# Feed-forward weights rounded in the front, bias added on GpSimd, full-height down product

**Profile.** The page is one execution under the profiler, slowest core; times in us unless marked ns, Lnnn a source line. Parts: engine busy times, 40 slices in busy tenths (PEclk is TensorE's granted clock), DMA queues, the critical chain, the costliest instruction groups (busy, mean ns, idle before and its releaser), DMA issues. The chain is left out here.

```text
span 1304.2 us, 42767 instructions
## 1 busy us (share of the span) xinstructions
PE 1238.7 (95%) x18686; PEld 749.5 (57%) x18686; DVE 1137.9 (87%) x2186; ACT 710.2 (54%) x949; POOL 315.6 (24%) x372
## 2 busy tenths in 40 slices
PE   7998799999999999999999999999889999999998
PEld 4554256655655655656655555555346666666665
DVE  5787999999999999999999989999759888888884
ACT  2442066766767767767767767776632323233232
POOL 3553011021021021021021022012214333333332
PEclk9999899999999999999999999999779999999999
DMA  6789242143133133133133034001001111111100
GB/s 180 229 243 189 88 72 51 28 72 59 29 70 62 27 69 63 27 68 65 25 72 62 22 66 69 17 9 37 14 26 41 41 37 37 41 41 41 37 25 21
DMA packets 94360, 80.57 MB, mean 62 GB/s; under 512 B 37594, under 2 KB 82780, under 8 KB 94174
## 3 DMA queue, kind: packets, MB, share of 16 engines
q1 hardware_dynamic: 91002, 74.70, 25.3%
q10 hardware_dynamic: 3172, 3.15, 0.9%
HBM read 51.72 MB, written 26.08 MB: 60 GB/s over the span
## 5 line engine op out<-in xcount | busy, mean ns | idle before, releaser
L990 DVE TENSOR_REDUCE part_max<-banks 128x1 f32<-128x512 f32 (+3 forms) x1120 | 697.1, 669 | 43.1 <-PE banks L925 22.9
L1091 ACT ACTIVATE probs<-banks 128x1024 f32<-128x1024 f32 (+3 forms) x640 | 542.2, 895 | 247.5 <-PE banks L949 246.6
L920 PE MATMUL banks<-k_in,q_in 96*32 96x512 bf16 (+3 forms) x5120 | 445.0, 352 | 24.0 <-DVE part_max L990 20.2
L949 PE MATMUL banks<-q_in,k_in 99*32 99x512 bf16 (+3 forms) x5120 | 350.5, 351 | 2.4 <-DMA q_in<-neg_rows_dram 1.8
L902 PE MATMUL banks<-probs,v_in 128*32 128x256 f32 (+2 forms) x4608 | 340.8, 370 | 6.5 <-POOL probs L1135 6.0
L920 PEld LDWEIGHTS banks<-k_in,q_in 96*32 96x32 bf16 x5120 | 148.2, 95 | 145.5 <-DVE part_max L990 62.8
L949 PEld LDWEIGHTS banks<-q_in,k_in 99*32 99x32 bf16 x5120 | 137.5, 97 | 93.6 <-ACT probs L1091 8.3
L902 PEld LDWEIGHTS banks<-probs,v_in 128*32 128x32 f32 x4608 | 135.6, 110 | 88.0 <-POOL probs L1135 12.8
L1135 POOL TENSOR_SCALAR_AFFINE_SELECT probs<-probs 128x512 f32<-128x512 f32 x128 | 83.5, 652 | 411.0 <-ACT probs L1091 411.0
L1435 PE MATMUL banks<-spare,hqT 128*128 128x352 f32 x512 | 162.1, 470 | 2.1 <-ACT hqT L1420 2.1
L1435 PEld LDWEIGHTS banks<-spare,hqT 128*128 128x128 f32 x512 | 95.7, 192 | 61.0 <-issue 11.3
(11 more groups left out here) (124 smaller groups left out, 1001.8 us busy)
## 6 DMA issues: line engine op xcount, KB each, us to landing
q_in<-q_parts SPq DMA_DIRECT2D x48, 192.0 KB, 4.5
k_in<-k_parts SPq DMA_DIRECT2D x48, 192.0 KB, 5.0
q_parts<-spare SPq DMA_DIRECT2D x16, 384.0 KB, 5.4
k_parts<-spare SPq DMA_DIRECT2D x16, 384.0 KB, 6.0
v_rows<-spare SPq DMA_DIRECT2D x8, 512.0 KB, 6.9
v_stage<-v_rows SPq DMA_DIRECT2D x8, 512.0 KB, 4.3
inv_rep<-inverse_sums SPq DMA_DIRECT2D x128, 32.0 KB, 2.1
y_cols<-o_sb SPq DMA_DIRECT2D x128, 32.0 KB, 1.7
```

The source lines that it names most:

```text
L920: mm = pe.matmul(banks[c:c + STRIP, bank, at:at + keys], q_in[0:KR, first + i, q0 + c:q0 + c + STRIP], k_in[0:KR, first + i, j * GT:j * GT ...
L949: mm = pe.matmul(sT[c:c + STRIP, h, lo:GT], k_in[:, buf * QUAD + h, kt * P + c:kt * P + c + STRIP], q_in[:, buf * QUAD + h, qb * GT + lo:( ...
L990: dve.reduce_max(part_max[:, qb % 2, h0:h0 + nh, t, j:j + 1], banks[:, bank, 0:nh * keys].rearrange("p (h k) -> p h k", h=nh), AX.X).then_ ...
L1091: act.activation(probs[:, s % 2, 2 * p:2 * p + 2, lo:GT], sT[:, 2 * p:2 * p + 2, lo:GT], ACT.Exp)\
```

**Starting point.**

| | before |
|---|---|
| median of three runs | 1302.91 us (1302.31 to 1304.71) |
| profiled execution: its time / its span | 1305.96 us / 1304.2 us |
| TensorE (PE) busy | 1238.7 us, 95% |
| VectorE (DVE) busy | 1137.9 us, 87% |
| ScalarE (ACT) busy | 710.2 us, 54% |
| GpSimd (POOL) busy | 315.6 us, 24% |
| mean granted TensorE clock | 0.981 |

**Reference program.**

```python
def fp4_quant_dequant(x):                       # blocks of 16 along the last dim
    xb = x.reshape(shape[:-1] + (shape[-1] // 16, 16))
    scale = jnp.maximum(jnp.max(jnp.abs(xb), axis=-1, keepdims=True) / 6.0, 1e-12)
    xn = xb / scale
    return (_GRID[jnp.searchsorted(_MID, jnp.abs(xn))] * jnp.sign(xn) * scale).reshape(shape)

h = _layernorm(x) * (1 + ca) + sa
x = x + ga * (softmax(causal(q @ k.T / 4)) @ v @ w_proj + b_proj)   # q, k, v = split(h @ w_attn + b_attn)
h = _layernorm(x) * (1 + cb) + sb
x = x + gb * fp4_linear(silu(fp4_linear(h, w_gate)) * fp4_linear(h, w_up), w_down)
```

**Modification.** The three rounding instructions of each weight piece move from the last quad to the front, one piece per block, with the magnitude on ScalarE beside them (one buffer instead of six); the scaling moves ahead of the block's first remainders. The transposes start at step 21 of the last quad instead of 31, one every three slots instead of every two, and the gates move from steps 29 and 30 to 19 and 20. In the feed-forward phase GpSimd adds the gated bias to x, and the last part of the down product runs over 128 rows, of which 64 are zeros.

```diff
@@ front, VectorE
+            def weight_round(i):
+                weights, scale, inv = weight_piece(kept, i)
+                big = magnitude[0:weights.shape[0], 0:weights.shape[1]]
+                dve.wait_ge(magic, i + 1)
+                links = Chain(dve, round_own, 3 * i)
+                links(dve.scalar_tensor_tensor(out=weights, in0=big, scalar=FLOOR, in1=weights, op0=ALU.max, op1=ALU.subtract))
+                links(dve.scalar_tensor_tensor(out=weights, in0=big, scalar=FLOOR, in1=weights, op0=ALU.max, op1=ALU.subtract))
+                links(dve.tensor_tensor(blocks16(weights), blocks16(weights), widen16(scale), ALU.mult))
...
                     take_moments(n + 2)
+                if n >= 2:
+                    weight_scale(n - 2)
                 for what, m in ORDER:
                     if what == "first":
                         first_rest(n, m)
                 if n == 1:
                     fold(1)
+                if n >= 3:
+                    weight_round(n - 3)
                 take_v(n)
-                if n >= 2:
-                    weight_scale(n - 2)
+            weight_round(N - 3)
@@ front, ScalarE
+            def weight_magnitude(i):
+                weights, scale, inv = weight_piece(kept, i)
+                act.wait_ge(kept["normed"], i + 1)
+                need(act, round_own, 3 * i)
+                act.activation(magnitude[0:weights.shape[0], 0:weights.shape[1]], weights, ACT.Abs, scale=UP * BELOW)\
+                   .then_inc(magic, 1)
...
+                    if (what, m) == ("rest", 2) and n >= 2:
+                        weight_magnitude(n - 2)
@@ attention
-BIG_QUADS, BIG_AT = (4, 5, 6), {13: 0, 29: 1}
-ROUND_AT = {20: 0, 21: 1, 23: 2, 24: 3, 26: 4, 27: 5}
-GATE_AT, FOLD_AT = {29: 0, 30: 3}, 32
-MOVE_FROM, MOVES = 31, 2 * 2 * CT + 3 * CT
+GATE_AT, FOLD_AT = {19: 0, 20: 3}, 22
+MOVE_FROM, MOVES = 21, 2 * 2 * CT + 3 * CT
...
-        wanted += [(MOVE_FROM * SLOTS + 2 * i, ("move", i)) for i in range(MOVES)]
+        wanted += [(MOVE_FROM * SLOTS + 3 * i, ("move", i)) for i in range(MOVES)]
...
-                if kind == "last" and s in ROUND_AT:
-                    weight_round(dve, ROUND_AT[s])
...
-                if G in BIG_QUADS and s in BIG_AT:
-                    weight_magnitude(act, 2 * (G - BIG_QUADS[0]) + BIG_AT[s])
@@ feed-forward
-            pool.memset(ones[:], 1.0).then_inc(consts, 1)
...
+                if (t := tile(s, par, 1)):
+                    n, b = t
+                    pool.wait_ge(x_in[b], 16 * turn(n, b))
+                    pool.tensor_tensor(xt[:, b, :], xt[:, b, :], gab[:, b, :], ALU.add).then_inc(x_biased, 1)
...
+            dve.memset(wdT_g[IW[NK - 1]:P, :, NK - 1, :], 0.0).then_inc(consts, 1)
...
-                    dve.wait_ge(x_in[b], 16 * turn(n, b))
+                    dve.wait_ge(x_biased, n + 1)
...
                     for k in range(CT):
-                        pe.matmul(banks[:, 1, 0:C], yT[:, b, k, :], wproj_g[:, b, k, :], start=(k == 0), stop=False)
-                    pe.matmul(banks[:, 1, 0:C], ones[:], gab[0:1, b, :], start=False, stop=True).then_inc(proj_mm, 1)
+                        mm = pe.matmul(banks[:, 1, 0:C], yT[:, b, k, :], wproj_g[:, b, k, :], start=(k == 0),
+                                       stop=(k == CT - 1))
+                    mm.then_inc(proj_mm, 1)
...
-                    for k, w in enumerate(IW):
+                    for k in range(NK):
...
-                        mm = pe.matmul(banks[:, 7, 0:C], h2T[0:w, k, :], wdT_g[0:w, b, k, :],
+                        mm = pe.matmul(banks[:, 7, 0:C], h2T[:, k, :], wdT_g[:, b, k, :],
                                        start=(k == 0), stop=(k == NK - 1))
```

More of the change, by code:

```diff
@@ L262, in front_phase @@
         hT = sb("hT", [P, 2, CT, GT])
+        magnitude = sb("magnitude", [P, 1024])
+        magic, round_own = sem("magic"), sem("round_own")
         rest = sb("rest", [P, M, GT])
@@ L788, in attention_phase @@
         flip = sb("flip", [P, B, C])
-        magnitude = kept["spare2"][:, 0:6 * 1024].rearrange("p (i n) -> p i n", i=6)
         moves = weight_moves(kept)
@@ L799, in attention_phase @@
         wm_in, mod_mm, mod_ok, gates_ok = sem("wm_in2"), sem("mod_mm"), sem("mod_ok"), sem("gates_ok")
-        magic, quantised, wt_mm = (sem(n) for n in ("magic", "quantised", "wt_mm"))
-        round_own = sem("round_own")
+        wt_mm = sem("wt_mm")
         gates_own = sem("gates_own")
@@ L970, in tensor_part @@
                             if which == 0:
-                                pe.wait_ge(quantised, 6)
+                                for u in range(2):
+                                    pe.wait_ge(kept["parts_out"][u], 16 * 2 * CT * NG)
+                                    pe.wait_ge(kept["v_out"][u], 16 * NG)
                             for part, at, w in moves[which][1]:
@@ L1030, in vector_part @@
             assert chain.n == own_links(kind)
[L1032 to L1049, removed]
         def keep_off_zero(dve, k):
@@ L1188, in ffn_phase @@
         xt, yT = kept["xt"], kept["yT"]
-        ones = sb("ones3", [1, P])
         x2 = sb("x2", [P, NTILE, C])
@@ L1203, in ffn_phase @@
         out_sb = sb("out_sb", [P, 2, C])
-        y_in, x_in = kept["y_in"], kept["x_in"]
+        y_in, x_in, x_biased = kept["y_in"], kept["x_in"], sem("x_biased")
         out_done = [sem(f"out_done{i}") for i in range(2)]
```

**After the run.** Slower: a run takes 0.56% more time than it did.

The kernel became slower: 1311.04 us as the median of five runs (1310.77 to 1313.47) against 1303.07 us before in the same comparison, a ratio of 1.0056 with a 95% interval of 1.004 to 1.0072.

A forecast was written before the change was run, and what follows sets the result against it. TensorE was taken to limit the feed-forward step, with VectorE becoming the limit there and in the front's later blocks. Terms: 1302.9 - 27 + 14 - 5 = about 1285 us, between 1271 and 1299 us.

The forecast's parts named there:

- The front was to pay 14 us: Front: about 20 us of rounding added to VectorE, partly absorbed by idle time, makes VectorE the later blocks' limit; 14 us more.
- the 5.5 us left there take in a part: Middle of the front: VectorE, busy 27.51 of 33 us, absorbs part of the added rounding in its remaining 5.5 us.
- The rounding was priced at 20 us: Front, VectorE: 1.22 us per 88x1024 instruction, three for each of four pieces, some 2.5 us for each of two shorter.
- The feed-forward phase was to gain 27 us: Feed-forward steps: TensorE loses 0.9 to 1.3 us each, VectorE becomes the limit; 0.9 us over some 30 steps.
- may slow it a little: Feed-forward phase: the bias add on GpSimd may slow VectorE a little; no separate size given.
- The last quad was to gain 5 us: Last quad: TensorE's 3.20 us wait for VectorE's copies goes, with some of the 0.74-clock stretch; 5 us less.
- The way that was named for a slower end: Front rounding slowed beside GpSimd costs 25 us, feed-forward gains only 17 us: about 1311 us; chance of slower 0.06.

**Why the prediction was wrong.**

The change made the kernel 0.56% slower (1311.04 against 1303.07 us), where 1285 us and a faster kernel were forecast with a chance of 0.89. The main cause is the front: VectorE's first row maximum of the attention, which marks its end, came 29.5 us later (147.35 instead of 117.85 us), because VectorE's order there had no room for the rounding and the scaling was moved out of a place where it helped. That is more than the 9.8 us that the last quad and the 15.0 us that the feed-forward phase gave back. With the rounding and ScalarE's wait for it left out of the front, the front ended 21.3 us earlier than with them. The kernel before with nothing but the scaling moved ahead of the remainders ended its front 6.5 us later and took 1313.84 us, against 1304.34 us for the kernel before beside it. The two together are 27.8 of the 29.5 us; the rest was not taken apart.

The steps one by one:

- **The front was to pay 14 us: wrong, it paid 29.5.** The step that failed is the overlap: of 20 us of rounding, "the 5.5 us left there take in a part", the 5.5 us being VectorE's idle time in 33 us of the front. That idle time was not room. VectorE works in a fixed order, and it stood idle because the remainder of q or k waits for ScalarE's copy (0.61 and 1.26 us in each block). Those waits are still there with the rounding behind them: from 40 us to the end of the front they add up to 13.6 us before and 12.2 us after. A block grew from 12.1 to 18.4 us, of which the rounding is 4.7 us; none of it was taken in. Over the whole front the rounding took 25.5 us and leaving it out gave back 21.3 us, because VectorE then waited longer elsewhere, for x 4.8 instead of 2.9 us.
- **The rounding was priced at 20 us; it took 25.5 us.** The price of 1.22 us an instruction came from a row of the last quad with no instruction of GpSimd beside it. In the front the first of the three instructions met GpSimd's subtractions for q and k and took 2.15 us. The trace of before had shown that this can happen: in the same last quad the eighteen instructions took 22.3 us, the slowest of them 2.18 us, beside GpSimd.
- **The move of the scaling had no price at all**, and it cost 6.5 us of the front in the kernel that made it alone. By that kernel's timeline, the scaling had stood between the values and the next normalising, where it gave the load of x time to land and kept the normalising apart from GpSimd's work. With it gone from there, normalising took 2.11 instead of 1.37 us and VectorE waited up to 2.1 us a block for x. How the 6.5 us divide between the two was not measured.
- **The feed-forward phase was to gain 27 us: the mechanism was right, the size was not; it gained 15.0.** TensorE lost the small matmuls and the waits at their edges, and VectorE became the limit, as forecast. The term that was mis-sized is that the bias add "may slow it a little": the instruction that runs beside the addition takes 921 ns instead of 485. Without the addition (and so without the attention's bias) the phase took 318.2 us, 27.5 us less than before, so the addition on GpSimd cost 12.5 us, and the forecast was in effect one of a kernel without it.
- **The last quad was to gain 5 us: right in kind, it gained 9.8.** TensorE's 3.20 us wait for VectorE's copies went, and its idle time fell by 3.6 us in all. The other 6.2 us came with the granted clock, whose mean over the quad rose from 0.93 to 1.00, so that the same 1434 matmuls took 78.0 instead of 84.2 us. This second part was in part luck: in the kernel without the rounding and in one with a second buffer for the magnitudes, whose last quad is the same, TensorE stood idle the same 5.2 us, but the clock was 0.96 and the quad took 86.2 and 86.4 us instead of 83.3. Why the clock differed there is open.
- The way that was named for a slower end, 1311 us, with 25 us lost in the front by a rounding slowed beside GpSimd and 17 us gained in the feed-forward phase by a VectorE slowed by the bias add, is close to what happened, and 0.06 was too little for it. That its total meets the measured 1311.04 us is luck: 1302.9 + 25 - 17 leaves out the last quad, which gave 9.8 us, and the move of the scaling, which cost 6.5. The rows that would have raised its chance were in the trace: VectorE's waits in the front end with ScalarE, not with TensorE, and rounding beside GpSimd was already slow.

On the sharing between the two engines: the Trainium skill, SBUF — State Buffer, section "Who interferes with whom", says that a VectorE instruction with two inputs in SBUF contends with a GpSimd instruction that reads SBUF, and one with at most one such input, outside certain modes, does not. The traces agree for two inputs: the rounding (magnitude and weights, both in SBUF) went from 1.22 to 2.15 us beside GpSimd, and the first normalising of the feed-forward step from 485 to 921 ns. The normalising of the front, with x alone as such an input, was slowed as well, from 1.37 to 2.11 us for four; whether it runs in one of those modes no run here shows.

**What to carry to other kernels.**

Idle time of an engine is room only if its own order can use it: look at what ends the waits, and if the engine waits for an answer to its own last result, its order is the limit and new work is added almost in full. Price an instruction by rows with the same neighbours on the other engines as where it is to stand; the same instruction took 1.22 us with GpSimd idle and 2.15 us beside it. And work that looks movable may be covering a load or keeping two engines apart, so a move needs a price of its own.

**What the runs showed of the hardware.**

An addition of 128x256 on GpSimd, 0.72 us long, lengthened the VectorE instruction beside it by 0.44 us in every step, and so cost 12.5 of the 27.5 us that the feed-forward phase gained without it. Not every VectorE instruction suffers: the product of gate and up, which reads one of its inputs from PSUM, took 0.89 us the first time, when GpSimd stood idle, and 0.88 us in a later step, where a GpSimd multiplication ran across it. The timeline of the changed kernel shows all three:

```profile
999.15 0.89 DVE L1380 TENSOR_TENSOR act_in<-gate,banks 128x704 f32<-128x704 f32 x1 [2.46 <-PE banks L1439]
...
1144.92 0.88 DVE L1380 TENSOR_TENSOR act_in<-gate,banks 128x704 f32<-128x704 f32 x1
1145.08 1.39 POOL L1304 TENSOR_TENSOR act_in<-xk_q,sc_q 128x704 f32<-128x704 f32 x1 [4.02 <-DVE xk_q L1373]
...
1150.01 0.72 POOL L1300 TENSOR_TENSOR xt<-xt,gab 128x256 f32<-128x256 f32 x1
1150.07 0.94 DVE L1357 SCALAR_TENSOR_TENSOR hn<-x,mv,mod 128x256 f32<-128x256 f32 x1
```

Before, the weight load waited 0.33 us ahead of the one-row matmuls, ahead of the 64-row matmuls, and again ahead of the next matmuls of 128 rows behind each: four times a step, 25.5 us between 1000 and 1200 us. Those waits are gone from all steps there once every matmul has 128 rows. The Trainium skill, TensorEngine Tiling (Array Packing), section "Key Properties", says that a change of tiling mode drains TensorE, which would be such a wait; the runs took the shapes away all at once and do not show it for each edge.
